# Attention mask added by VectorE instead of a matmul, next-layer weights copied in six parts, first-layer score tiles in pairs

## The diff under test

The mask is held in SBUF as a float32 tile. The mask matmuls are gone; a new VectorE step (`masked`) adds the mask while it takes the scores from PSUM into `prob`, and the maximum and the subtraction then read `prob`. The weight copy at a change of layer is split from four parts into six, each waiting for its own readers. The orders of jobs of all engines, their banks and ages are new; in the first layer the score tiles `S` stand in pairs.

```diff
-PE0_JOBS = [("B0", 6), ("S3", 4), ("B1", 0), ("S4", 2), ("V0", 6), ("S5", 0), ("V1", 4), ("D0", 6), ("S6", 0),
-            ("z", 7), ("S7", 2), ("T", 4), ("W", 5), ("D1", 6), ("D2", 6), ("K", 4), ("D3", 6), ("Q", 2), ("A0", 0),
-            ("S0", 4), ("S1", 6), ("A1", 2), ("S2", 0)]
+PE0_JOBS = [("S4", 4), ("S5", 6), ("D1", 0), ("S6", 2), ("S7", 4), ("W", 1), ("K", 6), ("Q", 1), ("D2", 0),
+            ("D3", 0), ("S0", 6), ("S1", 0), ("A0", 4), ("S2", 2), ("S3", 6), ("A1", 0), ("B0", 2), ("V1", 4),
+            ("B1", 0), ("V0", 2), ("T", 7), ("z", 1), ("D0", 0)]
...
-PE_JOBS = [("AV1", 2), ("S0", 6), ("q1", 2), ("qT1", 4), ("kT1", 0), ("F2", 7), ("F1", 6), ("S1", 4), ("F0", 3),
-           ("k1", 0), ("M0", 2), ("Y", 7), ("M1", 2), ("V0", 4), ("PT0", 0), ("xf", 7), ("V1", 2), ("AV0", 0),
-           ("PT1", 2), ("q0", 4), ("xnT", 0), ("qT0", 6), ("k0", 0), ("kT0", 6)]
+PE_JOBS = [("V1", 2), ("PT0", 0), ("xf", 6), ("q0", 4), ("AV0", 0), ("PT1", 2), ("k0", 0), ("xnT", 6), ("qT0", 2),
+           ("kT0", 6), ("AV1", 2), ("S0", 4), ("qT1", 2), ("F1", 1), ("q1", 6), ("kT1", 4), ("F2", 2), ("F0", 3),
+           ("S1", 0), ("M0", 6), ("k1", 4), ("Y", 7), ("M1", 6), ("V0", 0)]
...
                     elif kind == "S":
-                        for a in range(2):
-                            r = slice(a * KEYS, (a + 1) * KEYS)
-                            if a == 1:
-                                pe.wait_ge(done[f"evq{n}"], upto(i))
-                                pe.wait_ge(done[f"evk{n}"], upto(i))
-                            nc.tensor.matmul(pair[:, a * BANK:(a + 1) * BANK].rearrange("p (h n) -> p h n", n=KEYS),
-                                             rows_bf[r, n, :], mask_bf[r, :].unsqueeze(1).to_broadcast([KEYS, NPAIR, KEYS]),
-                                             start=True, stop=True)
+                        pe.wait_ge(done[f"evq{n}"], upto(i))
+                        pe.wait_ge(done[f"evk{n}"], upto(i))
+                        pe.sem_inc(scores_begun, 1)
...
-                                                            kTs[r, hp, at:at + KEYS], start=False,
-                                                            stop=True, skip_group_check=True)
+                                                            kTs[r, hp, at:at + KEYS], start=True, stop=True)
...
+                def masked(t):
+                    name = f"mk{t}"
...
+                        nc.vector.tensor_tensor(prob[:, t], ps, mask[:, t, :].unsqueeze(1).to_broadcast([P, HEADS, KEYS]), ALU.add)\
+                            .then_inc(done[name], 1)
+
+                def scores(t):
...
-                        link(nc.vector.tensor_reduce(mx[:, t, :], ps, AX_X, ALU.max))
-                        nc.vector.tensor_tensor(prob[:, t], ps, mx[:, t, :].unsqueeze(2).to_broadcast([P, HEADS, KEYS]),
+                        link(nc.vector.tensor_reduce(mx[:, t, :], prob[:, t], AX_X, ALU.max))
+                        nc.vector.tensor_tensor(prob[:, t], prob[:, t], mx[:, t, :].unsqueeze(2).to_broadcast([P, HEADS, KEYS]),
...
-                        for name in ("q0", "k0", "q1", "k1"):
-                            act.wait_ge(done[name], upto(i - 1))
-                        nc.scalar.activation(cur[:, C_QK:C_V], stage[:, C_QK:C_V], ACT.Copy).then_inc(stepped["qk"], 1)
...
+                        nc.scalar.activation(cur[:, 0:INNER], stage[:, 0:INNER], ACT.Copy).then_inc(stepped["queries"], 1)
...
+                        nc.scalar.activation(cur[:, INNER:C_V], stage[:, INNER:C_V], ACT.Copy).then_inc(stepped["keys"], 1)
...
-                        nc.scalar.activation(cur[:, C_W1:C_ALL], stage[:, C_W1:C_SC], ACT.Copy).then_inc(stepped["ffn"], 1)
+                        nc.scalar.activation(cur[:, C_W1:C_W2], stage[:, C_W1:C_W2], ACT.Copy).then_inc(stepped["ffn"], 1)
...
+                        nc.scalar.activation(cur[:, C_W2:C_ALL], stage[:, C_W2:C_ALL], ACT.Copy).then_inc(stepped["results"], 1)
```

More of the change, by code:

```diff
@@ L50 @@
 C_W1 = C_WO + NPAIR * DIM
[L51 to L55, removed]
+C_F = C_W1 + 2 * DI
+C_W2 = C_F + 2 + NDI
+C_Y = C_W2 + NDI * DIM
+C_ALL = C_Y + NDI + 1
+C_SC = C_ALL
 C_STAGE = C_SC + 4 * HD
@@ new lines @@
+AGE = {"V1": 1, "PT0": 2, "xf": 3, "q0": 0, "AV0": 2, "PT1": 2, "k0": 0, "xnT": 3, "qT0": 1, "kT0": 1, "AV1": 2,
[8 rows of a table added]
+BANKS = {"V": 2, "PT": 2, "xf": 1, "q": 2, "AV": 2, "k": 2, "xnT": 1, "qT": 2, "kT": 2, "S": 2, "F": 1, "M": 1, "Y": 1}
+BANK_OF = dict(PE_JOBS)
+FREED = {"V1": "evv1", "PT0": "evp0", "xf": "xn", "q0": "rq0", "AV0": "evO0", "PT1": "evp1", "k0": "rk0",
+         "xnT": "evxn", "qT0": "evq0", "kT0": "evk0", "AV1": "evO1", "S0": "mk0", "qT1": "evq1", "F1": "st1",
+         "q1": "rq1", "kT1": "evk1", "F2": "st2", "F0": "st0", "S1": "mk1", "M0": "xm", "k1": "rk1", "Y": "ya",
+         "M1": "xm", "V0": "evv0"}
@@ L94 @@
+FIRST = ("q0", "k0", "V0")
 TURNS = max(AGE.values()) + 1
@@ L219, in build @@
         ident = sb("ident", [P, P])
-        mask_bf = sb("mask_bf", [P, KEYS], BF16)
-        rows_bf = sb("rows_bf", [P, TPS, P], BF16)
+        mask = sb("mask", [P, TPS, KEYS])
         rot = sb("rot", [P, 4, TPS, HD])
@@ L295, in build @@
         made = {name: sem("first_" + name) for name in dict.fromkeys(map(series, AGE0))}
-        done = {name: sem("done_" + name) for name in (*AGE, "ln") if name[:2] != "dv"}
+        done = {name: sem("done_" + name) for name in (*AGE, "ln") if name[:2] != "dv" and name[0] != "w"}
         v_in = [sem("v_in_0"), sem("v_in_1")]
-        stepped = {name: sem("stepped_" + name) for name in ("qk", "values", "outputs", "rotary", "ffn")}
+        stepped = {name: sem("stepped_" + name) for name in ("queries", "keys", "values", "outputs", "rotary", "ffn", "results")}
         const_in = sem("const_in")
         set_up = sem("set_up")
-        const_ready = sem("const_ready")
         x_in = sem("x_in")
@@ L317, in build @@
         av_begun = sem("av_begun")
+        scores_begun = sem("scores_begun")
         block = ctx.enter_context(nc.Block())
@@ L330, in _ @@
             sp.dma_start(wv0_sb, wv0).then_inc(wv_in, 16)
-            sp.dma_start(mask_f, c_mask).then_inc(mask_in, 16)
+            sp.dma_start(mask[:], c_mask).then_inc(mask_in, 16)
             sp.dma_start(x_state[:, TPS:TILES, :], x_tiles[:, TPS:TILES, :]).then_inc(x_rest, 16)
@@ L344, in next_layer @@
             def next_layer(layer):
-                for name in ("qk", "values"):
+                for name in ("queries", "keys", "values"):
                     sp.wait_ge(stepped[name], upto(layer * SEQS))
                     sp.sem_inc(sp_passed, 1)
-                for name in ("outputs", "rotary", "ffn"):
+                for name in ("outputs", "rotary", "ffn", "results"):
                     sp.wait_ge(stepped[name], upto(layer))
@@ L353, in _ @@
             sp.dma_start(cur[:, 0:C_V], weights[0][:, 0:C_V]).then_inc(stage_in, 16)
-            sp.dma_start(cur[:, C_V:C_ALL], weights[0][:, C_V:C_SC]).then_inc(stage_in, 16)
+            sp.dma_start(cur[:, C_V:C_ALL], weights[0][:, C_V:C_ALL]).then_inc(stage_in, 16)
             sp.dma_start(stage[:, C_SC:C_STAGE], scales[0].partition_broadcast(P)).then_inc(stage_in, 16)
@@ L559, in run @@
                         if name in FIRST:
-                            pe.wait_ge(stepped["values" if kind == "V" else "qk"], upto(i))
+                            pe.wait_ge(stepped[{"q": "queries", "k": "keys", "V": "values"}[kind]], upto(i))
                         at = {"q": C_QK, "k": C_QK + INNER, "V": C_V}[kind]
@@ L709, in denominators @@
                             .then_inc(made["eD"], 1)
+                outputs(1)
+                values(1)
+                values(0)
+                inputs()
+                squares(4)
+                squares(5)
                 squares(6)
-                inputs()
                 squares(7)
-                denominators()
                 keys()
                 queries()
+                denominators()
                 squares(0)
                 squares(1)
+                squares(2)
                 outputs(0)
-                squares(2)
-                outputs(1)
                 squares(3)
[L723 to L726, removed]
             act.wait_ge(set_up, 1)
@@ L796, in outputs @@
                                              ACT.Copy).then_inc(done[name], 1)
-                def in_place():
-                    act.wait_ge(stage_in, upto(step.layer) * (16 * STAGE_DMAS))
-                    return isinstance(step.layer, int) and step.layer == 0
                 def guesses():
@@ L811, in guesses, with in_place, query_weights, key_weights @@
                         nc.scalar.activation(guess[:], logs[:], ACT.Exp, scale=-0.5).then_inc(done["lnex"], 1)
+                def in_place():
+                    act.wait_ge(stage_in, upto(step.layer) * (16 * STAGE_DMAS))
+                    return isinstance(step.layer, int) and step.layer == 0
+                def query_weights():
```

(148 more changed lines are left out.)

38 lines of the change are left out of this document (10 added, 28 removed), and 23 rows, old and new, of tables (AGE, AGE0).

## What the kernel has to compute

```python
# first layer, per chunk of 128 tokens
attn = jnp.einsum('bhid,bhjd->bhij', qi, ki) * mask        # qi, ki: second-order features
num  = jnp.einsum('bhij,bhje->bhie', attn, vi) + jnp.einsum('bhid,bhde->bhie', qi, S)
yi   = num / (den[..., None] + EPS)
...
# six layers: attention in windows of 32, each with the 32 keys before it
q = l2norm(q) * qs; k = l2norm(k) * ksc                     # then rotary with a scale
mask = (it < jb) | (it > jb + w) | (jb == -1)
sim = jnp.einsum('bhwie,bhwje->bhwij', bq, bk2) * QK_SCALE
sim = jnp.where(mask, -jnp.finfo(sim.dtype).max, sim)
attn = jax.nn.softmax(sim, -1)
out = jnp.einsum('bhwij,bhwje->bhwie', attn, bv2)
x = out @ Wo + x
# feed-forward: layer norm, W1, a * gelu(gate), W2, residual
```

## The kernel as it stood

| What | Value |
|---|---|
| Time, median of 3 runs (range) | 1894.81 us (1890.7 to 1897.02) |
| The profiled execution: its own time, its span | 1894.27 us, 1892.3 us |
| PE busy (TensorE matmuls) | 1794.9 us, 95% |
| DVE busy (VectorE) | 1353.4 us, 72% |
| POOL busy (GpSimd) | 1269.2 us, 67% |
| ACT busy (ScalarE) | 1149.9 us, 61% |
| Chain that ended last, share of the span on PE | 84% |
| From 100 to 200 us (first layer): PE, DVE, ACT busy | 100.00, 57.17, 42.49 us of 100 |
| From 1000 to 1400 us (six layers): PE, DVE, POOL busy | 389.98, 299.53, 314.51 us of 400 |

### Profiler output for the unedited kernel

The page is one execution under the profiler, slowest core; times in us unless marked ns, Lnnn a source line. Parts: engine busy times, 40 slices in busy tenths (PEclk is TensorE's granted clock), DMA queues, the critical chain, the costliest instruction groups (busy, mean ns, idle before and its releaser), DMA issues.

```text
span 1892.3 us, 76813 instructions
## 1 busy us (share of the span) xinstructions
PE 1794.9 (95%) x32960; PEld 1315.1 (69%) x32960; DVE 1353.4 (72%) x2080; ACT 1149.9 (61%) x1409; POOL 1269.2 (67%) x740
## 2 busy tenths in 40 slices
PE   8999878999999999999999999999999999999984
PEld 5767636677777776777776777776777767777763
DVE  4555676777878777787867878686777767777754
ACT  4444355566766666666665666665666566666653
POOL 0000077778887877888877788787878777787840
PEclk9999989999999999999999999999999999999997
DMA  3000011232213151221412222331222413122220
GB/s 134 1 1 0 1 43 44 72 116 53 72 47 79 42 142 42 56 69 50 131 44 65 61 58 67 101 83 42 69 56 62 122 43 76 49 70 55 62 66 23
DMA packets 67910, 116.83 MB, mean 62 GB/s; under 512 B 14304, under 2 KB 19552, under 8 KB 66272
## 3 DMA queue, kind: packets, MB, share of 16 engines
q1 hardware_dynamic: 67808, 115.66, 23.0%
HBM read 20.18 MB, written 1.05 MB: 11 GB/s over the span
## 4 chain that ended last, share of the span: by engine, by line
PE 84%; issue 5%; SPq 3%; DMA 2%; DVE 2%; POOL 2%; ACT 2%; POOLq 0%; ACTq 0%; DVEq 0%
PE psum L563 24%; PE psum L393 14%; PE psum L603 10%; PE psum L609 8%; PE psum L584 7%; PE psum L621 6%; PE psum L627 3%; PE psum L470 2%; DMA v<-v_sb 2%; PE psum L491 2%; SPq L375 2%; PE psum L458 2%; PE psum L575 1%; PE psum L507 1%; PE psum L478 1%
## 5 line engine op out<-in xcount | busy, mean ns | idle before, releaser
L563 PE MATMUL psum<-cur,xs 128*128 128x512 f32 x1152 | 562.7, 612 | 15.2 <-issue 5.9
L1279 POOL TENSOR_TENSOR t<-t 128x1024 f32<-128x1024 f32 x192 | 452.1, 2365 | 0.0
L1300 POOL TENSOR_TENSOR t<-t,nrm 128x1024 f32<-128x1024 f32 x192 | 365.7, 1915 | 91.6 <-DVE shift L1121 91.6
L1085 DVE TENSOR_TENSOR t<-psum,rot_l 128x1024 f32<-128x1024 f32 x192 | 234.3, 1220 | 239.4 <-ACT sq L743 213.9
L1289 POOL TENSOR_TENSOR sums<-sq 128x512 f32<-128x512 f32 x192 | 244.8, 1275 | 157.3 <-ACT sq L743 155.5
L563 PEld LDWEIGHTS psum<-cur,xs 128*128 128x128 f32 x1152 | 204.6, 194 | 172.6 <-issue 155.2
L743 ACT ACTIVATE sq<-psum 128x1024 f32<-128x1024 f32 x192 | 196.5, 1023 | 180.0 <-PE psum L563 179.5
L1306 POOL TENSOR_TENSOR prob<-prob,rden 128x1024 f32<-128x1024 f32 x96 | 182.5, 1901 | 98.1 <-DVE rden L1142 98.1
L1087 DVE TENSOR_TENSOR t<-psum,rot_l 128x1024 f32<-128x1024 f32 x192 | 233.3, 1215 | 0.0
L603 PEld LDWEIGHTS psum<-pT,v 64*64 64x64 f32 x12288 | 192.4, 137 | 57.5 <-issue 57.4
L753 ACT ACTIVATE v_sb<-psum 128x1024 f32<-128x1024 f32 x96 | 98.4, 1025 | 214.4 <-PE psum L563 182.2
(11 more groups left out here) (109 smaller groups left out, 2618.1 us busy)
## 6 DMA issues: line engine op xcount, KB each, us to landing
v<-v_sb SPq DMA_DIRECT2D x576, 128.0 KB
v<-v_sb SPq DMA_DIRECT2D x288, 64.0 KB
stage<-weights SPq DMA_DIRECT2D x5, 1561.5 KB, 8.7
stage<-weights SPq DMA_DIRECT2D x5, 1024.0 KB, 4.8
cur<-weights SPq DMA_DIRECT2D x1, 1561.5 KB, 9.8
cur<-weights SPq DMA_DIRECT2D x1, 1024.0 KB, 7.7
out<-x_state SPq DMA_DIRECT2D x2, 512.0 KB, 3.2
x_state<-x SPq DMA_DIRECT2D x1, 896.0 KB, 8.7
```

What stands on the lines that cost most here:

```text
L563: last = nc.tensor.matmul(pair[:, c:c + BANK], xs[:, n * P:(n + 1) * P], cur[:, at + c:at + c + BANK], start=True, stop=True)
L1085: nc.vector.tensor_tensor(c1, src.rearrange("p (h d) -> p h d", d=HD), own, ALU.mult)
L1279: nc.gpsimd.tensor_tensor(t1[:, t, half, :], t1[:, t, half, :], t2[:, half, :], ALU.add)\
L1300: nc.gpsimd.tensor_tensor(r, r, n, ALU.mult).then_inc(done[name], 1)
```

## Expected

The prediction took TensorE to bound both stages; 31 us from the mask matmuls, 16 us from first-layer pairs and 3 us from layer changes sum to 50 us, giving 1845 us, range 1825 to 1868 us.

## Measured

New time over old: 1.0164, so slower.

The changed kernel takes 1927.74 us (median of four runs, 1924.82 to 1932.43), the kernel before 1894.89 us beside it: a ratio of 1.0164, with a 95% interval from 1.0142 to 1.0186. It is slower, where 1845 us was forecast. The profiled executions have spans of 1930.6 and 1892.3 us, 38.3 us apart.

A forecast was written before the change was run, and what follows sets the result against it.

The forecast's parts named there:

- TensorE bounds the kernel before in both stages: Whole kernel: TensorE is busy for 100 of 100 us in the first layer and 390 of 400 us in the six.
- Removing the mask matmuls takes 31 us off the path: Six layers: two mask matmuls of 0.32 us a turn leave TensorE's chain; over 96 score tiles 31 us.
- VectorE's two more passes a turn are not the limit: Six layers: two passes of about 1.22 us make VectorE busy for about 27 of 31.3 us a turn.
- The first layer gains 16 us from score tiles in pairs: First layer: four pairs a turn instead of one pair and six single tiles; 20 us, counted as 16.
- A change of layer costs 18 us in all before, and 3 us of that are gained: Five turns with a layer change, 35.49 against 31.88 us, cost 18 us; the six-part copy gains 3 us.
- The new order leaves the path from the scores to the transposed weights long enough, so the turn is TensorE's work, 31.3 us: Six layers: path from scores to transposed weights stays about as long or longer, with a turn of 31.3 us.
- The strongest way to slower: VectorE becomes the pace with 33 us a turn, and the time ends near 1927 us: Six layers: VectorE's 27 us of work sets the turn, 82 us more over 48 turns; slower by over 0.3%: chance 0.07.

The follow-up runs named there:

- all links loosened: Changed kernel with second token copy, roots before the square (ScalarE), half sums behind normalisations (GpSimd) and table load moved: 1893.80 us, ratio 0.9965 to kernel before.

## Review

### Why the prediction was wrong

The changed kernel measured 1927.7 us, 1.0164 times the 1894.9 us before; the forecast was 1845 us.

**The main cause** is the new order of the jobs. It closes two rings of waits that go round once per turn and take longer than TensorE's own work, so that TensorE, which had run an ordinary turn without a gap, stands still for 1.6 us of every turn of 33.3 us. Over 40 turns of the six layers TensorE's idle time rose from 24.5 to 74.4 us, while its busy time fell by 24.6 us, about what the mask matmuls had taken. In the first ring GpSimd copies the tokens of the next sequence early in its order, but the copy waits for the last value product of the sequence before; the rotary sum, the weights, the half sums and two normalisations queue behind it, and TensorE's key transposes wait for these. In the second, ScalarE loads the gelu table, 1.28 us, between the roots (the inverse square roots of the norms) and the first attention output, while TensorE waits for that output and for the layer-norm output after it, 0.87 and 0.48 us a turn once the token copy no longer waits. The number that shows it: with a second copy of the tokens (0.6 us of extra GpSimd work per turn) and the table load moved behind the second attention output, and nothing else changed, the kernel took 1891.5 us, 0.9948 times the kernel before (0.9928 to 0.9968). The copy alone gave a ratio of 1.0077 and the load alone 1.0114, and an ordinary turn of 32.8 and 33.2 us against 32.4 us for both: each edit alone meets the other ring. TensorE's idle time in the 40 turns fell to 47.2 us with both.

The two rings explain about half of the miss. The forecast stands for a ratio of 0.974; the two edits bring 1.016 down to 0.995, and an ordinary turn of 32.4 us is still longer than the 31.9 us before.

Step by step:

- *TensorE bounds the kernel before in both stages.* This held: the chain of an ordinary turn was almost wholly matmuls.
- *Removing the mask matmuls takes 31 us off the path.* The size was right where the order lets it through: with the mask matmuls put back into the changed kernel a turn grew by 0.65 us, for two pairs of 0.32 us, and the ratio to the kernel before from 1.0164 to 1.0289. It is no gain by itself: with the mask moved to VectorE in the old orders the kernel took 1.0081 times the kernel before.
- *VectorE's two more passes a turn are not the limit.* Right for the changed kernel: with no mask at all, neither matmuls nor passes, 40 turns took 1346.41 us against 1346.43 us. It would have been wrong in the old orders, where the chain of a turn ran over the passes and turns took 32.5 to 33.1 us. Dividing busy time by the turn, 27 of 31.3 us, does not tell the two cases apart; what matters is whether the passes lie on a way that must go round once a turn.
- *The first layer gains 16 us from score tiles in pairs.* Right in kind: its turn went from 27.76 to 25.64 us, 17 us over 8 turns. By the first roots of the six layers 10.4 us of it are left.
- *A change of layer costs 18 us in all before, and 3 us of that are gained.* Mis-sized: I read one slow turn per layer, but several are slow. Eight turns with a change of layer in them took 264.2 us on average, 9.0 us more than eight ordinary ones of 31.9 us, and 3.8 us more after, at 33.19 us a turn: over five changes 26 us less, not 3. That the copy in six parts did this is not shown. With the mask moved to VectorE in the old orders and the old copies kept, the excess fell to 5.7 us too (265.8 us for eight turns, the shortest ordinary ones at 32.51 us); a turn that has waits of its own hides it. Nor is ScalarE's weight copy in the waits of the slow turns before: at one change of layer TensorE waited 2.05 us behind a transfer of values of 7.87 us, and 2.49 us for a layer-norm output that VectorE had held up by 4.7 us. Part of the excess is TensorE's clock: just behind these waits the granted clock was 0.65 and 0.57 for 3.4 and 6.8 us, a mixture of its two levels (2.4 and 1.2 GHz), and a group of four 128x512 products took 3.62 us there, and 1.93 us at its place in an ordinary turn. Over the 40 turns the mean granted clock was 0.98 before and 0.99 after.
- *The new order leaves the path from the scores to the transposed weights long enough, so the turn is TensorE's work, 31.3 us.* **This is the step that failed.** I followed one path through the new order and took it for all; the ordinary turn took 33.2 to 33.3 us. The path that broke goes from the last value product over GpSimd to the key transposes; it was to be seen in the diff, where the last value product became the first job of TensorE's turn and the token copy moved ahead of the rotary sum and the second weights on GpSimd. Its operations have their prices in the profile before: 0.6 + 2.4 + 1.9 + 1.3 + 1.9 + 1.9 us on GpSimd, 10 us in a row. The trace of the changed kernel has 10.9 us there, with a wait of 0.63 us ahead of the normalisations, against 9.3 us of jobs that TensorE has between those two points (10.9 us less its waits of 1.63 us).
- *The strongest way to slower: VectorE becomes the pace with 33 us a turn, and the time ends near 1927 us.* Time and turn came out so by luck, and the reason is still wrong: taking VectorE's passes away changed nothing. A forecast of 1927 us for that reason would have led to work on VectorE, which had room.

**What stays open.** The two rings don't explain the filling of the pipeline. The first six turns of the six layers took 219.0 us against 201.0 us before, and still 219.3 us in the kernel with both rings shortened. From 280 to 437 us TensorE waited for nothing that the profile shows for 15.4 us after, 8.7 us before, and its mean granted clock from 290 to 435 us was 0.95 against 0.98. Why the new order has more of these waits was not tried. Nor does any run show a turn of 31.3 us: with all links loosened it is 32.3 us. In the changed kernel a turn less its waits is 31.7 us, so TensorE's own jobs take about 0.4 us more than the forecast had; why was not tried either.

### What to carry to other kernels

When engines run fixed orders of jobs and one of them never waits, a new order has to be tested against every way that goes round once a turn, not by busy shares: start at each wait of the busiest engine, follow it back over the in-order neighbours on the other engines until it returns to that engine, and add up the durations. The candidates are buffers with one copy (who must have read before it is written again?) and long operations that an in-order engine does ahead of a short, awaited one, such as a table load. And shorten rings in pairs before judging an edit: here one edit alone took the ordinary turn from 33.2 to 32.8 us and the other left it at 33.2 us, while both together gave 32.4 us and turned 1.6% slower into 0.5% faster.

### What the runs showed of the hardware

Small VectorE steps can last as long as the GpSimd operation beside them. The first two of VectorE's steps for the roots (the inverse square roots of the norms), on 128x68 values, each with two inputs in SBUF, took 0.23 us where GpSimd stood idle; where GpSimd was at work on SBUF they took 1.24 and 1.20 us and ended 0.08 us after the GpSimd operation did. Over the whole run the second of them averaged 1.02 us in the changed kernel and 0.24 us before. The Trainium skill says in "SBUF — State Buffer", section "Who interferes with whom", that a VectorE instruction with two SBUF inputs contends with a GpSimd instruction that reads SBUF, and that the order of issue decides which of the two blocks. The trace agrees, with ends 0.08 us after GpSimd's.

Two tiles of 32 rows on different rows of TensorE's array run almost for the price of one: in TensorE's timeline three of the four pairs of first-layer score tiles in a turn took 0.95 to 1.06 us, where one tile alone took 0.92 us in the timeline of the kernel before. The fourth pair took 1.58 us.
